# New orders of the steps of the second layer's heads on four engines, with one to two unread TensorE products in each turn

**Trace summary.** The page is one execution under the profiler, slowest core; times in us unless marked ns, Lnnn a source line. Parts: engine busy times, 40 slices in busy tenths (PEclk is TensorE's granted clock), DMA queues, the critical chain, the costliest instruction groups (busy, mean ns, idle before and its releaser), DMA issues.

```text
span 605.0 us, 21783 instructions; the slowest of 8 cores (592.3 to 605.0 us)
## 1 busy us (share of the span) xinstructions
PE 523.5 (87%) x9469; PEld 343.4 (57%) x9469; DVE 411.1 (68%) x680; ACT 373.6 (62%) x639; POOL 300.9 (50%) x333
## 2 busy tenths in 40 slices
PE   0787879956998899899899899989998997999994
PEld 0353334433576676676576666657665765866552
DVE  6989814676687788779768767876877783315136
ACT  3237858946457776775766767576756744347544
POOL 0000020059458768668857856785785676632001
PEclk9999979987589899899989979998988995589998
DMA  7800000000000000000000000000000005000000
GB/s 226 299 4 2 0 1 1 0 2 3 4 3 2 4 4 2 3 3 4 3 3 3 3 3 3 3 3 3 4 3 2 4 3 159 3 2 1 2 0 35
DMA packets 5375, 12.29 MB, mean 20 GB/s; under 512 B 480, under 2 KB 2592, under 8 KB 4896
## 3 DMA queue, kind: packets, MB, share of 16 engines
q1 hardware_dynamic: 5280, 10.89, 5.6%
HBM read 10.37 MB, written 0.52 MB: 18 GB/s over the span
## 4 chain that ended last, share of the span: by engine, by line
PE 55%; DVE 11%; ACT 9%; issue 8%; POOL 2%; DVEq 0%; ACTq 0%; SPq 0%; POOLq 0%
PE bank L395 41%; PE wide L395 12%; PE bank L400 2%; DVE aw L871 2%; DVE al L874 1%; ACT aw L766 1%; ACT at L690 1%; ACT L683 1%; DVE st L998 1%; ACT at L758 1%; ACT dl L796 1%; DVE ks L888 1%; DVE gm L958 1%; POOL kq L1075 1%; ACT cq L779 1%
## 5 line engine op out<-in xcount | busy, mean ns | idle before, releaser
L1075 POOL TENSOR_TENSOR kq<-kq,dec 128x512 f32<-128x512 f32 x96 | 114.8, 1196 | 71.1 <-PE bank L395 68.8
L395 PE MATMUL wide<-xn,packs 128*128 128x512 f32 x128 | 71.0, 683 | 4.1 <-SPq L109 2.9
L395 PE MATMUL bank<-kq,ks 128*32 128x32 f32 (+2 forms) x2944 | 68.0, 213 | 5.5 <-POOL ks L1078 4.8
L395 PEld LDWEIGHTS bank<-kq,ks 128*32 128x32 f32 (+1 forms) x2944 | 56.1, 123 | 23.5 <-issue 9.8
L1078 POOL TENSOR_TENSOR ks<-ks,dec 128x256 f32<-128x256 f32 x96 | 65.0, 677 | 0.0
L796 ACT ACTIVATE dl<-bank 128x128 f32<-128x128 f32 x64 | 17.8, 278 | 73.5 <-PE bank L395 73.4
L1063 POOL TENSOR_TENSOR o<-o,q 128x512 f32<-128x512 f32 x16 | 22.4, 1401 | 79.3 <-ACT o L801 79.3
L1075 POOL TENSOR_TENSOR kq<-kq,al 128x512 f32<-128x512 f32 x16 | 25.7, 1605 | 55.2 <-PE bank L395 55.2
L395 PEld LDWEIGHTS bank<-gm,akk 32*32 32x32 f32 (+1 forms) x2432 | 40.2, 122 | 16.3 <-issue 9.2
L998 DVE SCALAR_TENSOR_TENSOR st<-st,etot,bank 128x128 f32<-128x128 f32 x48 | 16.6, 347 | 44.2 <-PE bank L395 43.6
L395 PE MATMUL bank<-gm,akk 32*32 32x16 f32 (+2 forms) x2432 | 45.6, 195 | 1.1 <-issue 1.1
(11 more groups left out here) (268 smaller groups left out, 1294.9 us busy)
## 6 DMA issues: line engine op xcount, KB each, us to landing
packs<-in_packs SPq DMA_DIRECT2D x1, 2104.0 KB, 16.8
z_wab<-in_wab SPq DMA_DIRECT2D x1, 1152.0 KB, 11.1
kst<-in_w SPq DMA_DIRECT2D x1, 1024.0 KB, 13.7
vs<-in_w SPq DMA_DIRECT2D x1, 1024.0 KB, 15.5
z_x_tok<-in_x SPq DMA_DIRECT2D x2, 256.0 KB, 6.2
z_x_chan<-in_x_t SPq DMA_DIRECT2D x1, 512.0 KB, 10.0
at<-in_w SPq DMA_DIRECT2D x1, 512.0 KB, 4.4
cq<-in_w SPq DMA_DIRECT2D x1, 512.0 KB, 5.7
```

The lines of the kernel that those rows point to most:

```text
L395: return nc.tensor.matmul(out, lhsT, rhs, start=start, stop=stop, **tile)
L1075: G.tensor_tensor(x, x, ahead[:, part].unsqueeze(1).unsqueeze(3).to_broadcast([P, 2, n // 2, h]), ALU.mult).then_inc(lup, 1)
```

**Starting point.**

| what | value |
|---|---|
| median of 3 runs (lowest to highest) | 604.71 us (603.78 to 605.51) |
| the profiled execution: its own time | 606.84 us |
| span of its slowest core, core 1 (all cores 592.3 to 605.0) | 605.0 us |
| granted TensorE clock, core 1 (all cores 0.911 to 0.928) | 0.911 |
| busy on core 1: TensorE, VectorE, ScalarE, GpSimd | 523.5, 411.1, 373.6, 300.9 us |
| chain that ended last: share of TensorE, VectorE, ScalarE, issue | 55%, 11%, 9%, 8% |
| one steady turn (from `Cd` of chunk 0 at 286.16 to that at 337.61) | 51.45 us |
| granted clock in stretches of 5 us: 480 to 500; 500 to 505; 505 to 530; 530 to 535; 535 to 560 | 1.00; 0.57; 0.50; 0.52; 1.00 |
| the same, 145 to 150; 150 to 165; 165 to 170; 355 to 360 | 0.57; 0.50; 0.88; 0.50 |
| TensorE busy in 495 to 500; 500 to 505; 505 to 510; 510 to 515 | 3.52; 3.74; 4.57; 3.12 us |

**Reference program.**

```python
q, k, v = (silu(short_conv(x @ W.T, w)) for ...)      # 4 taps, split in 8 heads of 128
q = scale ** 2 * _rmsn(q, EPS_QK); k = scale * _rmsn(k, EPS_QK)
g = -exp(A_log) * softplus(x @ Wfa.T @ Wfb.T + dt_bias)
beta = sigmoid(x @ Wb.T)
def step(S, inputs):                                   # over the 1024 tokens
    q_t, k_t, v_t, g_t, b_t = inputs
    S = S * exp(g_t)[..., None]
    kv = einsum('bhd,bhdv->bhv', k_t, S)
    delta = b_t[..., None] * (v_t - kv)
    S = S + k_t[..., None] * delta[:, :, None, :]
    return (S, einsum('bhd,bhdv->bhv', q_t, S))
s = (rmsn(out, EPS_NORM) * o_norm_w * sigmoid(gate)) @ Wo.T
y = chosen expert's W2 @ gelu(W1 @ x + b1) + b2        # 4 experts, one per token
x = x + s * silu(y)
```

**Patch.** The lists of all four engines are written in a new order. On TensorE a step `H` is added, a product of the identity with 256 columns of xn into the bank `b_inv`, which nobody reads: `H1c` in each issue of TURN, `H0c` and `H1c` in LAST. `C0d` of a head is moved from the start of the next turn to the end of its own, with `+L1a` ahead of it. On ScalarE, `Sv` (silu of v), which stood in the middle of the chain, and `Q` stand ahead of the copy `X6`, and the copy `G6` goes behind the turn's end. On VectorE `Eg`, `M4` and `Eq` go over into the next turn. The step `j` that the diff adds is used in no list. The hunk of FILL, cut here, reorders the lead-in in the same way.

```diff
@@ -129,38 +129,38 @@
 
 
 TURN = {
-    "pe": """L1a -C0d -C0s L1b -C1r +Pa -C1d Va -C1s -C2r X1 -C2d L2a -C2s -C3r +Pk G1 -C3d L2b L3a -C3s -C4r
-        -C4d -C4s L3b -C5r X2 -C5d Vb -C5s +Pq -C6r L4a -C6d G2 -C6s L4b -C7r L5a -C7d X3 Pg -Oa -Ob
-        G3 +Pv L5b X4 L6a G4 L6b -Na X5 -Nb G5 +M0 +L0a +M2 +L0b -Wa -Wb X6 Ka Kb G6 +M4""".split(),
-    "act": """-C0d Sv e3 L1 -C1d +Ba +Ue -C2d +Ul X1 -C3d H +Pk Va -C4d L2 +F h4 -C5d L3 +Sk X2 Vb -C6d +Pq L4
-        -C7d +Z X3 Pg -Oa +Sq e5 -Ob +Pv L5 X4 +Q L6a L6b -Na X5 -Nb h6 X6 Ka Kb G6""".split(),
-    "dve": """-C0s -C1r G0 Y0 L0 -C1s -C2r L1 -C2s -C3r +E -C3s G1 -C4r +T01 -C4s +T02 -C5r +T03 L2 Y1 -C5s -C6r
-        L3 -C6s G2 -C7r +T11 Y2 +T12 +T13 L4 +D G3 +Sq Y3 +T21 L5 +T22 G4 +T23 Y4 L6a L6b +Dq -Ra
-        -Rb G5 -Wa Y5 -Wb +M3 Eg +M4 Eq""".split(),
-    "pool": """L1a L1b L2a L2b L3a L3b L4a L4b L5a -Oa -Ob L5b L6a L6b +L0a +L0b +J""".split(),
+    "pe": """L1b -C0s -C1r +Pa -C1d -C1s Va -C2r X1 -C2d L2a -C2s -C3r +Pk -C3d G1 -C3s L2b L3a -C4r H1c -C4d
+        -C4s Vb L3b -C5r X2 -C5d -C5s +Pq -C6r L4a G2 -C6d L4b -C6s X3 -C7r L5a -C7d Pg -Oa -Ob +Pv
+        G3 L5b L6a X4 G4 L6b -Na X5 -Nb G5 +M0 +L0a -Wa -Wb +L0b +M2 X6 Ka Kb G6 +M4 +L1a C0d""".split(),
+    "act": """-G6 -C0d e3 L1 -C1d +Ba +Ue -C2d +Ul X1 H Va +Pk -C3d +F -C4d L2 h4 L3 Vb -C5d +Sk X2 +Pq -C6d L4 +Z
+        -C7d X3 Pg -Oa +Sq -Ob +Pv e5 L5 X4 L6a L6b -Na X5 -Nb h6 +Sv +Q X6 Ka Kb""".split(),
+    "dve": """-Eg M4 -C0s G0 -C1r L0 Y0 L1 -C1s -C2r -Eq -C2s -C3r +E -C3s G1 -C4r +T01 -C4s +T02 -C5r +T03 L2 Y1
+        -C5s L3 -C6r G2 -C6s -C7r +T11 +T12 Y2 +T13 L4 +D +Sq G3 Y3 +T21 L5 +T22 G4 L6a Y4 +T23 +Dq
+        L6b -Ra -Rb G5 -Wa -Wb Y5 +M3""".split(),
+    "pool": """L2b L3a L3b L4a L4b L5a -Oa L5b -Ob L6a L6b +L0a +L0b +J +L1a +L1b +L2a""".split(),
 }
...
 LAST = {
-    "pe": """-C0d -C0s -C1r L1a L1b -C1d -C1s -C2r -C2d X1 -C2s L2a -C3r -C3d -C3s L2b L3a -C4r G1 -C4d Va L3b
-        -C4s X2 -C5r L4a -C5d G2 -C5s L4b -C6r Vb -C6d X3 -C6s L5a z0 L5b -C7r G3 -C7d u16 Pg -Oa X4
-        -Ob G4 -Na u17 d16 -Nb u18 X5 L6a L6b u19 d17 G5 -Wa d18 u20 X6 -Wb Ka u21 Kb d19 u22 G6 d20
-        C0d d21 C0s z1 u23 C1r u24 C1d l4 C1s u25 C2r d22 C2d d23 C2s u26 C3r d24 C3d l5 C3s u27 l6
-        C4r u28 C4d d25 C4s u29 C5r u30 C5d d26 C5s d27 C6r d28 C6d u31 C6s d29 C7r l7 d30 C7d d31
-        Oa Ob Na Nb Wa Wb""".split(),
-    "act": """-C0d L1 -C1d -C2d X1 H h7 -C3d L2 Sv -C4d Va y0 X2 L3 -C5d -C6d Vb X3 L4 -C7d Pg -Oa X4 z0 v16 -Ob
-        L5 z1 v17 e8 -Na v18 L6a X5 v19 e9 L6b -Nb v20 Ka v21 X6 Kb w4 G6 v22 C0d v23 C1d v24 C2d
-        v25 w5 m4 v26 C3d m5 v27 m6 C4d C5d v28 v29 C6d v30 v31 e10 m7 w6 C7d Oa w7 Ob Na Nb h11 y1""".split(),
-    "dve": """-C0s -C1r G0 -C1s Y0 -C2r L0 -C2s -C3r L1 -C3s -C4r G1 -C4s L2 Y1 -C5r L3 -C5s G2 -C6r Y2 -C6s L4
-        -C7r G3 Y3 G4 Y4 L5 -Ra L6a G5 -Rb Y5 -Wa Eg -Wb y0 L6b Eq C0s C1r C1s C2r C2s C3r C3s C4r
-        C4s C5r C5s C6r z1 C6s C7r s1 Ra Rb Wa y1 Wb""".split(),
-    "pool": """L1a L1b L2a L2b L3a L3b L4a L4b L5a L5b -Oa -Ob L6a L6b Oa Ob""".split(),
+    "pe": """-C0s L1b -C1r Va -C1d H0c -C1s -C2r X1 -C2d L2a H1c -C2s -C3r L2b -C3d G1 L3a -C3s -C4r L3b -C4d
+        -C4s z0 X2 L4a -C5r G2 L4b -C5d Vb -C5s u16 -C6r X3 -C6d L5a L5b -C6s G3 -C7r L6a -C7d X4 Pg
+        -Oa -Ob u17 G4 -Na u18 d16 L6b X5 u19 d17 d18 d19 -Nb -Wa u20 G5 -Wb u21 Ka d20 X6 u22 G6 Kb
+        u23 d21 C0d u24 C0s l4 u25 C1r d22 d23 C1d l5 z1 C1s d24 C2r u26 C2d u27 C2s u28 C3r d25 u29
+        C3d d26 C3s l6 C4r d27 C4d u30 C4s u31 C5r l7 C5d d28 C5s d29 C6r C6d C6s d30 C7r d31 C7d Oa
+        Ob Na Nb Wa Wb""".split(),
+    "act": """-G6 -C0d L1 -C1d X1 -C2d H h7 -C3d Va y0 L2 L3 -C4d X2 -C5d L4 X3 -C6d Vb L5 -C7d Pg v16 -Oa X4 v17
+        e8 -Na v18 z0 -Ob L6a v19 e9 X5 -Nb v20 w4 L6b v21 X6 v22 Ka G6 Kb v23 C0d v24 m4 v25 C1d w5
+        C2d v26 v27 v28 m5 C3d v29 m6 C4d v30 v31 C5d m7 w6 z1 e10 C6d C7d Oa w7 Ob Na Nb h11 y1""".split(),
+    "dve": """-Eg -Eq M4 -C0s -C1r G0 -C1s Y0 -C2r L0 L1 -C2s -C3r -C3s -C4r G1 L2 Y1 -C4s L3 -C5r G2 L4 -C5s Y2
+        -C6r -C6s L5 G3 -C7r Y3 G4 Y4 -Ra L6a -Rb Eq -Wa L6b Y5 -Wb G5 y0 Eg C0s C1r C1s C2r C2s C3r
+        C3s C4r C4s C5r C5s C6r C6s C7r s1 Ra Rb y1 Wa z1 Wb""".split(),
+    "pool": """L2b L3a L3b L4a L4b L5a L5b L6a -Oa L6b -Ob Oa Ob""".split(),
 }
 
 def l1_attention(nc, xn, s_acc, y_out, beta, square, masks, packs, e, x1, out):
@@ -439,7 +439,21 @@
                     for sem in (kcopy, qcopy, xcopy, tlast):
                         pe.wait_ge(sem, upto(sem, ITEMS - 1))
 
+            def keep_busy():
+                mm(b_inv[:, 0:256], ident, xn[:, 0:256])
+
             def step(s, i, p):
+                if s[0] == "j":
+                    pe.wait_ge(e_gelu, int(s[1:-1]) + 1)
+                    return keep_busy()
+                if s[0] == "H":
+                    l = int(s[1])
+                    pe.wait_ge(xcopy, upto(xcopy, i, min(l, LEVELS - 1)))
+                    if l >= LEVELS:
+                        pe.wait_ge(e_gelu, (27, 30)[l - LEVELS])
+                    return keep_busy()
                 if s[0] in "uvdwlmsxbz":
                     return experts(s[0], int(s[1:] or 0))
                 if s == "Pg":
```

More of the change, by code:

```diff
@@ L141 @@
 }
 FILL = {
[L143 to L148, removed]
+    "pe": """u0 u1 b Pa Pk u2 l0 u3 d0 u4 d1 d2 u5 d3 Pq u6 u7 u8 u9 d4 l1 d5 Pv u10 d6 u11 u12 d7 l2 d8 d9 d10
+        u13 l3 u14 d11 u15 d12 d13 d14 d15 M0 M2 L0a x L0b L1a M4""".split(),
@@ L149 @@
+    "act": """Ba Ue Ul b v0 Pk v1 v2 v3 v4 e0 F v5 m0 Pq v6 w0 m1 v7 v8 v9 h1 Sk Sq Pv v10 Z v11 m2 v12 m3 v13 w1
+        v14 v15 w2 h2 w3 Q x Sv""".split(),
+    "dve": """E T01 T02 T03 b T11 T12 T13 T21 D Dq T22 T23 Sq s0 x M3""".split(),
+    "pool": """L0a L0b L1a x J L1b L2a""".split(),
 }
 LAST = {
-    "pe": """-C0d -C0s -C1r L1a L1b -C1d -C1s -C2r -C2d X1 -C2s L2a -C3r -C3d -C3s L2b L3a -C4r G1 -C4d Va L3b
-        -C4s X2 -C5r L4a -C5d G2 -C5s L4b -C6r Vb -C6d X3 -C6s L5a z0 L5b -C7r G3 -C7d u16 Pg -Oa X4
-        -Ob G4 -Na u17 d16 -Nb u18 X5 L6a L6b u19 d17 G5 -Wa d18 u20 X6 -Wb Ka u21 Kb d19 u22 G6 d20
-        C0d d21 C0s z1 u23 C1r u24 C1d l4 C1s u25 C2r d22 C2d d23 C2s u26 C3r d24 C3d l5 C3s u27 l6
-        C4r u28 C4d d25 C4s u29 C5r u30 C5d d26 C5s d27 C6r d28 C6d u31 C6s d29 C7r l7 d30 C7d d31
-        Oa Ob Na Nb Wa Wb""".split(),
```

**Outcome.** Change in run time: +0.79%.

The kernel after takes 611.24 us (median of 13 runs) against 605.64 us of the kernel before (13 runs): a ratio of 1.0079, with a 95% interval of 1.0047 to 1.0111. It is slower, where 1% faster had been forecast.

A forecast was written before the change was run, and what follows sets the result against it. TensorE, busy 46.40 of 50 us, was taken to bound the steady turns. Gains of 2.5 us from waits, 1.5 us in the last turn and 2 us from the clock sum to 6 us: 598.7 us, between 589 and 606.

The forecast's parts named there:

- The count of waits: In the steady turns, five side-by-side pairs of chain steps instead of six win 0.4 us a turn net, 2.5 us in six.
- The product: In the steady turns, the unread product costs about 0.47 us, 0.37 us of it falling into the wait of C4d.
- The clock: In the last turn, a clock that holds gives back some 8 us; chance one in four, counted as 2 us.
- The wait of 1.92 us in the last turn: In the last turn, a chain product waits for ScalarE's copy; silu done a turn earlier wins 1.5 us.
- The way to the other side: Slower, 609 us, if moved silu and square delay copy X6 for G6 and nine unread products fit no waits; chance 0.15.

**Why the prediction was wrong.**

The kernel was forecast at 598.7 us and took 611.24 us. The main cause is TensorE's new steady order. It puts Pg right behind C7d and G4 right behind X4, each behind the very product whose copy by ScalarE it needs. With these two stretches alone put back in the kernel after, it ran at 601.07 us where the kernel before ran at 605.81 us, 1.1% faster in place of 0.8% slower; about 3.8 us of that are waits in six steady turns, and about 5.2 us are TensorE's clock, which spent 12 us less at 0.50. Both shares are estimates from one profiled execution of each kernel; why the clock falls for a shorter time is open.

Point by point:

- **The count of waits failed.** The prediction counted pairs of chain steps that stand side by side, six in the old list and five in the new, and took 0.4 us a turn as won, 2.5 us in six turns. The waits of the chain hardly fell, from 3.13 to 2.99 us a turn. C0d moved forward took 0.37 us off C0s, but C1r, now side by side with C0s, waits 0.38 in place of 0.07 us. C3s, which is in none of these pairs, waits 0.84 us, because the copy that it needs stands behind a copy of 1024 columns on ScalarE, and that took the place of a wait of C4r. And the count ended with the chain: it left out Pg (a projection) behind C7d, 0.37 us, and G4 (a product of the inverse) behind X4, 0.49 us, where a step outside the chain needs a copy too. At full clock the six turns became about 6.3 us longer.
- **The product was sized well and its place misread.** It was put at 0.47 us with 0.37 us of it inside a wait. Added alone to the old order it cost 0.4 to 0.6 us a turn at full clock, about all of its length. The wait of 0.38 us in front of C4d was gone there, and that of C5d grew from 0.07 to 0.24 us; where the rest went is open. Taken out of the new order, it gave back 0.2 us.
- **The clock was looked for in the wrong place.** The prediction put its stake on the last turn, with a chance of one in four that the clock held there. On core 1 of before the fall lasted 34.1 us, where the prediction read 30. The clock did hold better: 14.5 us at half clock in place of 29.4 us in that turn, mean of the cores. But the last turn became only 1.3 us shorter, where 0.43 us for each of these would be 6.4 us by the factor of the steady turns. The new last turn alone, on the old steady turns, does the same (1.9 us won with 14.5 us less at half clock), so the rest stays in that turn's own order; two unread products of 0.47 us are part of it. In the steady turns the prediction had the product only as a cost. There it pays by the clock: added alone to the old order it cut the time at half clock from 28.6 to 9.4 us and the kernel from 609.35 to 600.68 us. In the new order 20.5 us stayed at half clock with the product, and 8.5 us once the two pairs were parted.
- **The wait of 1.92 us in the last turn was read wrongly, and its end won nothing.** The prediction took 1.5 us as won there, as its copy was said to be held up by the silu of v and the level copies. ScalarE's timeline of before, core 3, shows three table loads for small functions in a row ahead of it:

```profile
507.04 1.28 ACT L753 ACT_TABLE_LOAD   x1
508.33 0.21 ACT L753 ACTIVATE small<-small 128x8 f32<-128x8 f32 x1
508.56 1.28 ACT L755 ACT_TABLE_LOAD   x1
509.85 0.21 ACT L755 ACTIVATE small<-small 128x8 f32<-128x8 f32 x1
510.08 1.28 ACT L685 ACT_TABLE_LOAD   x1
511.37 0.28 ACT L796 ACTIVATE dl<-bank 128x128 f32<-128x128 f32 x1
```

  They are in the new order too, again ahead of the copy of C3d, on core 3:

```profile
504.70 1.28 ACT L699 ACT_TABLE_LOAD   x1
506.00 0.28 ACT L810 ACTIVATE dl<-bank 128x128 f32<-128x128 f32 x1
```

  The wait itself is gone: TensorE's waits for other engines in that turn fell from between 4.2 and 5.0 us on a core to 2.1 us. But on each core it now stands still for 1.8 to 3.1 us in the middle of the product G1, on core 3 up to 507.02 us, which is past the end of that copy. Its idle time in the turn rose from 4.3 to 5.0 us, mean of the cores.
- **The way to the other side had the wrong mechanism.** It was said to end slower if the copy of X6 came late and nine products of 0.47 us fitted no wait, at 609 us. Neither X6 nor G6 waits in the steady turns of after. The time was near, the reason was not.

What stays open: the first C0d comes 0.6 us later in the profile of after, and the new lead-in was not tried alone. Nor were the two stretches tried alone in the kernel before, and the edit that put them back also moved two steps near them (G2 and L4b).

**What to carry to other kernels.**

When the order of a list changes, go through each step of it and ask which engine must answer between it and the step ahead, for all steps and not for the chain alone: parting two such pairs, which waited 0.9 us a turn together, made the difference between a slower and a faster kernel. Where TensorE is busy for nine tenths of a turn and its clock still falls for 3 to 10 us at a time, compare turns at equal clock and count the time at half clock by itself; a short unread product may win more by less time at half clock than its own length costs. A copy that is moved forward within a serial chain may only move the wait to the chain's next link, as it did here (0.84 us at one product, then 1.02 us at the next).

**What the runs showed of the hardware.**

**The clock falls without a long pause, and the order of short steps changes for how long.** TensorE was never idle for more than 2 us at a stretch in the steady turns, and the clock still fell from 1.00 (2.4 GHz) to 0.50 (1.2 GHz) in 44 of the 48 turns of the kernel before. In the new order with two copies of ScalarE swapped and no products it spent 10.2 us there in 22 of 48 turns, in the old order with the product in none. What sets the length of a fall is open: two falls of 10.2 and 3.4 us came after 7 us in which TensorE had been busy for 5.63 and 5.66 us.

**A third level of the clock.** In the profiled execution of after, cores 0 and 1 ran from about 546 us for some 54 us at 0.81, while cores 2 and 3 of the same die had 1.00, and their tails took about 6 us more (48.6 us on core 1, 42.9 us on core 2). The Trainium skill, in "TensorE: Matmul & The Clock Gate", Part 1, names a limit of the current that takes a die to 13/16 of the clock once three of its cores run dense matmuls. The level agrees; that it takes all cores of a die does not, and the measurement decides here. That it had two cores of the die follows from these rows, why it did not take the others is open. In four of the other executions all eight cores had 0.81 for 11 to 30 us between 95 and 140 us, each pair of neighbours (0 and 1, 2 and 3, and so on) from nearly the same time on.

**The load of instructions may be held up by other transfers.** In the last turn of after, on core 3, the product G1 stops after its first instruction:

```profile
504.29 0.20 PE L395 MATMUL bank<-xb,gmc 32*32 32x16 f32 x1
507.02 1.05 PE L395 MATMUL bank<-xb,gmc 32*32 32x16 f32 x63 [2.53 <-issue]
```

In the steady turns such a stop in mid-product takes 0.5 to 1.2 us. The DMA view of 493 to 504 us has no instruction queue in it, and its 16 engines are busy with the experts' late weights:

```profile
DMA packets 597, 2.13 MB, mean 194 GB/s; under 512 B 56, under 2 KB 56, under 8 KB 597
## 3 DMA queue, kind: packets, MB, share of 16 engines
q1 hardware_dynamic: 597, 2.13, 57.9%
```

The instruction queue, which otherwise moves a packet of 16 KB every 3 to 10 us, moved none from 491.7 to 504.5 us. The Trainium skill, in "Advanced Engine Details and Errata", ISA Cache, states a cache line of 16 KB, 256 instructions; the size of the packets agrees. That the weights' transfer held up the load is argued from these times and was not tried. In the kernel before the queue moved none either during that transfer (from 497.8 to 507.3 us on core 1), and no stop of that length followed.
